# Output and maxima transposes moved behind the value matmuls of a unit's first key step

### What does this kernel compute?

```python
x = x + cross_attention(layernorm(x), ctx, ctx)   # B=4, L=512, S=1024, D=256, 16 heads of 16
x = x + moe(layernorm(x))                         # 20 experts, the top 2 gates of a softmax

# the part around the change, for each batch and head:
scores = einsum('blhe,bshe->bhls', qp, kp)
attn = softmax(scale * scores)
out = einsum('bhls,bshd->blhd', attn, vp)
```

### What was edited?

The two turns are now issued after the four value matmuls of the unit's first key step, with their wait for the fourth exponential, and the wait for `out_copied` that guards the first of those value matmuls moves ahead with them. All instructions are the same; only TensorE's order changes.

```diff
                         keyed(unit, g, uu, 4)
 
+                        if uu == 0:
+
+                            wait(pe, out_copied, NG * b + g)
+                        weigh(unit, g, uu, 0)
                         if uu == 0 and not (first and g == 0):
                             pe.wait_ge(exp_done, 5 * unit + 4)
                             turn_out(NG * b + g, SINGLE)
                         if uu == 2 and not (last and g == NG - 1):
                             pe.wait_ge(exp_done, 5 * unit + 4)
                             turn_max(NG * b + g + 2)
-                        if uu == 0:
-
-                            wait(pe, out_copied, NG * b + g)
-                        weigh(unit, g, uu, 0)
```

### Where does the old version spend its time?

How to read it: one execution, slowest core, us unless ns; L and a number is a source line. 1 busy time by engine, 2 the same in 40 slices (tenths; PEclk the granted TensorE clock), 3 DMA queues, 4 the chain that set the end, 5 groups by cost and what they waited for, 6 DMA issues and landing times.

```text
span 736.5 us, 11371 instructions
## 1 busy us (share of the span) xinstructions
PE 672.0 (91%) x3649; PEld 392.0 (53%) x3649; DVE 562.6 (76%) x1007; ACT 341.4 (46%) x463; POOL 45.8 (6%) x38
## 2 busy tenths in 40 slices
PE   6878467999999999999999998879999999999997
PEld 5767222333333333333333334268888888888885
DVE  4887695889888989988989883178687677768665
ACT  4554004677777777777877886730400200110000
POOL 2000000000000000000000121123501000000000
PEclk9999655999999999999999999989999999999999
DMA  5998995145553345543345020223100000000000
GB/s 174 323 360 256 302 191 146 30 60 89 87 83 56 58 70 88 87 72 62 55 75 87 8 79 17 65 82 125 58 0 30 0 0 29 1 0 28 1 0 28
DMA packets 51780, 61.99 MB, mean 84 GB/s; under 512 B 14434, under 2 KB 37406, under 8 KB 51742
## 3 DMA queue, kind: packets, MB, share of 16 engines
q1 hardware_dynamic: 45406, 55.21, 32.8%
q10 hardware_dynamic: 6336, 6.29, 2.6%
HBM read 39.86 MB, written 21.23 MB: 83 GB/s over the span
## 4 chain that ended last, share of the span: by engine, by line
PE 63%; ACT 10%; DVE 10%; issue 4%; DMA 1%; SPq 0%; DVEq 0%; ACTq 0%
PE psum L1271 29%; PE psum L1174 11%; PE psum L1184 10%; ACT probs L830 9%; DVE max_part L917 8%; PE psum L1149 5%; PE psum L1211 2%; PE psum L1163 2%; DMA q_stack<-max_rows 1%; PE psum L1229 1%; PE psum L1155 1%; PE psum L1198 1%; ACT o_raw L818 1%; DVE total L1060 1%; PE psum L1221 0%
## 5 line engine op out<-in xcount | busy, mean ns | idle before, releaser
L917 DVE TENSOR_REDUCE max_part<-psum 128x2 f32<-128x1024 f32 x256 | 295.4, 1219 | 49.6 <-PE psum L1149 49.0
L830 ACT ACTIVATE probs<-psum 128x1024 f32<-128x1024 f32 (+1 forms) x320 | 259.1, 851 | 99.8 <-PE psum L1174 92.6
L1060 DVE SCALAR_TENSOR_TENSOR total<-psum,gates,total 128x256 f32<-128x256 f32 x320 | 137.4, 479 | 62.7 <-PE psum L1271 58.3
L1174 PE MATMUL psum<-q_stack,w_t 50*128 50x512 f32 x512 | 148.9, 481 | 17.9 <-ACT probs L830 7.3
L1174 PEld LDWEIGHTS psum<-q_stack,w_t 50*128 50x128 f32 x512 | 60.9, 188 | 155.2 <-ACT probs L830 128.6
L1149 PE MATMUL psum<-w_t,q_stack 48*128 48x512 f32 x512 | 124.5, 463 | 14.3 <-DVE max_part L917 8.5
L1184 PE MATMUL psum<-probs,w_t 128*17 128x512 f32 x1024 | 137.3, 608 | 0.0
L1271 PE MATMUL psum<-w_t,x_t 128*128 (+1 forms) x480 | 113.4, 395 | 0.0
L1271 PE MATMUL psum<-w_t,q_stack 128*128 (+1 forms) x480 | 110.5, 390 | 0.0
L1271 PEld LDWEIGHTS psum<-w_t,x_t 128*128 128x128 f32 x480 | 90.3, 190 | 19.0 <-issue 0.2
L1271 PEld LDWEIGHTS psum<-w_t,q_stack 128*128 128x128 f32 x480 | 89.7, 188 | 18.7 <-DVE total L1060 0.2
(11 more groups left out here) (109 smaller groups left out, 356.3 us busy)
## 6 DMA issues: line engine op xcount, KB each, us to landing
w_t<-k_parts SPq DMA_DIRECT2D x96, 128.0 KB, 4.7
k_parts<-stage SPq DMA_DIRECT2D x16, 512.0 KB, 7.8
q_stack<-q_parts SPq DMA_DIRECT2D x96, 64.0 KB, 3.9
w_raw<-in_L_ffn_We_dram SPq DMA_DIRECT2D x20, 256.0 KB, 4.8
v_parts<-v_stage SPq DMA_DIRECT2D x8, 544.0 KB, 8.9
w_t<-v_parts SPq DMA_DIRECT2D x16, 272.0 KB, 5.7
c_in<-in_ctx_dram ACTq DMA_DIRECT2D x8, 512.0 KB, 7.0
q_parts<-stage SPq DMA_DIRECT2D x8, 512.0 KB, 9.3
```

The lines of the kernel that those rows point to most:

```text
L830: nc.scalar.activation(probs[:, uu % 2, at:at + count, :], psum[:, bank:bank + count, :], ACT.Exp, scale=SCALE).then_inc(exp_done, 1)
L917: nc.vector.tensor_reduce(max_part[:, group % 2, 2 * h:2 * h + 2, t, half:half + 1], psum[:, bank:bank + 2, :], AX_X, ALU.max).then_inc(sc ...
L1060: nc.vector.scalar_tensor_tensor(out=total[:, LT * c + u, :], in0=psum[:, EXPERT + u, e * D:(e + 1) * D], scalar=gates[:, c % 2, u, bass.d ...
L1174: last = nc.tensor.matmul(psum[:, KEYED + n - at if count == 2 else SINGLE, :], k_stack[held, g, h, st * P:(st + 1) * P], q_stack[held, g, ...
```

### What were the times without the change?

| | before |
|---|---|
| median of 3 runs | 740.59 us (736.94 to 741.15) |
| the profiled execution's own time | 738.33 us |
| its span | 736.5 us |
| mean granted TensorE clock | 0.957 |
| busy: PE / DVE / ACT | 672.0 / 562.6 / 341.4 us |
| chain that ended last, by engine | PE 63%, ACT 10%, DVE 10%, issue 4% |
| of it, value matmuls (L1184) | 10% |
| of it, transposes of the output (L1163) | 2% |
| of it, keys x queries matmuls (L1174), queries x keys matmuls (L1149) | 11%, 5% |

### Did it help?

Change in run time: +0.78%.

| | before | after |
|---|---|---|
| median | 739.25 us (22 runs, 736.77 to 742.02) | 744.04 us (22 runs, 740.52 to 753.35) |
| ratio | | 1.0078, 95% interval 1.0055 to 1.0101 |
| the profiled execution's own time | 738.33 us | 743.62 us |
| its span | 736.5 us | 741.8 us |
| mean granted TensorE clock | 0.957 | 0.960 |

The change makes the kernel slower by 0.8%, about 5 us. The work is the same (11371 instructions in both), so the difference is looked for in waiting. Seven of the 22 executions of after had a mean granted clock of 0.947 to 0.949 and took 749 to 753 us; the other fifteen had 0.958 to 0.964 and a median of 742.68 us, which is still 3.4 us above before, so these seven are not what makes it slower, but they are part of the 4.8 us between the medians.

A forecast was written before the change was run, and what follows sets the result against it. It took TensorE, almost without a gap, as the bound, with the chain also through ScalarE's exponentials and sometimes VectorE's maxima. Stall +4.2 us less gains of 2.5 us gave +1.7 us: 742.3 us, range 738.3 to 745.5 us.

The forecast's parts named there:

- Slower, by the wait for the normalised output: Next unit's single key matmul waits for VectorE's product in its bank; net +1.7 us, slower by over 1% 0.06.
- The stall: Single key matmul starts at about 303.50 instead of 303.25, moving TensorE's later work: 15 x 0.28, about 4.2 us lost.
- The gain on the output turn: Overlap where the output turn began as the key matmuls ended: at most 0.07 us, counted as 15 x 0.05 = 0.7 us.
- The gain on the maxima: Bubble between last exponential and next unit on TensorE: up to 0.12 us won each, 15 x 0.12 = 1.8 us.
- The two ways out of the range: Turn's product comes earlier, stall vanishes: about 738 us; or later maxima copy delays DMA placing, 0.3 us each: about 747 us.

### Why was the prediction right, and which size was off?

**The main cause.** The turned output lies in the one bank that the next unit's single key matmul writes. Before, VectorE was done with normalising it 0.52 us ahead of that key matmul (302.73 and 303.25 us). With the turn behind the value matmuls it is done at 306.50 us, the key matmul waits for it, and starts 0.99 us after the unit's first one instead of 0.58 us. The unit takes 0.45 us more on the mean, 15 times over. With the output turn alone moved the kernel took 744.09 us against 738.46 us, as slow as with both, and with the turn of the maxima alone moved 736.52 us. With the same late turn, but TensorE's maxima scores and four value matmuls put ahead of that wait, it took 740.01 us, and with that order and the turns in front 742.71 us: there the moved turns win, though the order by itself costs 4.5 us (742.71 us against 738.25 us with the order as it was).

**Slower, by the wait for the normalised output: right.** The forecast was 742.3 us with 738.3 to 745.5 us as range; measured were 744.04 us. As a difference, +1.7 us were forecast and +4.8 us measured; that the time came as close as 1.7 us is partly luck, since the forecast was added to 740.59 us, the median of three runs, and 22 runs of the kernel before gave 739.25 us. The direction came from following the turned data to its reader and from there to who waits for the bank, though all TensorE work was unchanged.

**The stall, put at 0.28 us and 4.2 us in all: too small, the step that was mis-sized.** It measured 0.45 us on the mean and 6.7 us in all. The forecast took 0.25 us for the later start of the single key matmul (303.25 to 303.50) and added almost nothing. In the trace of after that start comes 0.41 us later against the unit's beginning in the group that was read, and 0.35 us on the mean of 13 groups (0.93 us against 0.58 us). Some 0.06 us of that is the earlier beginning of the unit itself, which the forecast had booked as a gain without taking it off VectorE's time; 0.07 us is VectorE, for which turn's end to the freed bank took 0.92 us (305.64 to 306.56) and not 0.85 us, the hand-overs among it; and the turn itself ended 0.03 us later than reckoned. The remaining step was missing altogether: behind a key matmul that had to wait the value matmuls start later, 0.66 us after it instead of 0.57 us (0.10 us on the mean of the groups). That the key matmul's weight load is the reason is likely and not shown by a run of its own: it started 0.24 us ahead of the matmul before, and now waits with it. This carried the delay of the value matmuls to 0.50 us (1.15 us behind the unit's first matmul before, 1.65 us after). The mean is a little less than this one group, because in seven of the 13 groups the single key matmul started 0.88 us behind the unit's first and not 0.97 to 1.00 us.

**The gain on the output turn, at most 0.07 us each: right.** It measured 0.06 us.

**The gain on the maxima, 0.12 us each: nearly right.** At the place that was read it was 0.13 us, on the mean of the 13 groups 0.08 us. In four of them there had been less to win (from the last exponential's end to the next unit's first it had been 0.67 us before, not 0.82 us, and 0.06 us was won), and in the fourteenth, where TensorE has other work at this place, the unit with uu = 2 became 0.30 us longer and the one behind it 0.21 us shorter. With the turn of the maxima alone moved the kernel took 736.52 us against 738.46 us, which cannot quite be told from no difference (ratio 0.9978, 0.9953 to 1.0004).

**The sum.** Forecast: 4.2 - 1.8 - 0.7 = +1.7 us. Measured, in the same terms: 15 x 0.45 = 6.7, less 15 x 0.08 = 1.2, less 15 x 0.06 = 0.9, so +4.6 us. The two gains together were 0.4 us smaller than forecast, the stall 2.5 us larger, so most of the error is the stall's.

**The two ways out of the range: neither came.** VectorE did take up the turn sooner, as the prediction allowed (before, its reduction held it until 0.16 us after the turn's end, now it starts 0.04 us after it), but this was far from enough for the stall to vanish. The later copy of the maxima (ScalarE took it up at 317.01, 0.26 us after it had run out of other work) did not make their placing late: ScalarE's pause ahead of each group stayed at 0.68 us.

The Trainium skill says in "Perfetto Trace Analysis", section "Optimizing Tensor Performance", that independent groups of matmuls should rotate through PSUM banks so that the evacuation of one overlaps the matmuls of the next. This case's trace agrees from the other side: where turned output and a key matmul share one bank, the evacuation of 0.71 us (0.27 and 0.44 us in the chain) went onto the chain as soon as the turn moved closer to the next write.

What stays open: seven of 22 executions of the changed kernel had a granted clock near 0.948 and took about 750 us, and none of the ten with the output turn alone moved did (0.953 to 0.964). There is no trace of such an execution, so where it lost its clock isn't known.

### What carries over to other kernels?

When the order on a busy engine is changed, its own work often sums to the same; follow each moved result to its reader, and from the reader to the next write of the same buffer, and compare that moment with the moment of need. In this kernel the producer in front of a hand-over to another engine was better issued first and its filler behind it: 0.98 us of value matmuls behind the turn hid the 0.97 us from the turn's end to the end of VectorE's multiply. The same late turn cost nothing against the early one once TensorE had other work ahead of the wait. A wait in the middle of TensorE's order cost here 0.1 us more than its length.

### What did the runs show of the hardware?

Four value matmuls, each with 17 output rows in its own strip of 32 partitions of one bank, take 0.98 us together, and two of them take 0.97 us (310.60 to 311.57 in the kernel with the turns in front and the set split around the wait). Splitting such a set 15 times cost about 0.91 us each: the kernel took 753.86 us with the split and 742.71 us with the same order and the set whole. The Trainium skill says in "TensorE: Matmul & The Clock Gate", section "Part 3: Packing small matmuls — row/col tiling", that small matmuls in different parts of the array run at the same time; these rows agree.

A key matmul that had to wait for its bank has its weight load (0.18 us) start together with it and takes 0.50 us in the timeline (306.56); the same one in the middle of others, with its load 0.24 us ahead, takes 0.40 us (303.25).
